# Row maxima split on GpSimd, value results stored as they are and normalised in routing, in a transformer layer's kernel

### What is the reference?

```python
x = layernorm(x_in); y = layernorm(x) * w + b
q, k, v = y @ wq, y @ wk, y @ wv                     # 16 heads of 16
weights = softmax(q @ k.T / 4 + causal, axis=-1)     # 128 (batch, head) pairs, 1024 x 1024
x1 = x_in + x + concat(weights @ v) @ wo
h = layernorm(x1)
gates = softmax(h @ w_red @ normalised(wg).T); idx = argmax(gates)      # 8 experts
out = x1 + (gelu(h @ W1[idx] + b1[idx]) @ W2[idx] + b2[idx]) * max(gates)
```

### What does the change do?

In attention the maxima are split by GpSimd before they are turned, as four small operations over 128 partitions (three parts and a part of zeros); two bf16 multiplications with the identity turn them, as entries m0 and m1 of the second pass's steps, ScalarE copies them out of PSUM, and one DMA writes the three rows. The value results are no longer turned back: ScalarE copies them out of PSUM as before, and they are stored to memory with their sums, not normalised. One pair's sums are loaded, inverted by VectorE and stored while a later group runs. In routing the unturned results and the inverted sums, repeated over each head's 16 rows, are loaded into the memory of the query and key stacks, whose last loads are over by then, and VectorE multiplies them into the operand of wo; the first four chunks are loaded during the last group. The order of the steps is a new string: S is a step of the second pass, F one of the first, W a weighing of values. The query parts lie by head and half in memory, so that a stack's load takes 12 DMAs in place of 18, and there are three stacks in place of four. PSUM of the product with wo has two buffers in place of one.

```diff
+def feed_views(feed, n):
+
+
+    slot, part = (GROUPS + n % FEEDS // 2) % STACKS, n % 2
+    views = []
+    for stack in (feed["kst"][:, slot].rearrange("p h n -> p (h n)"),
+                  feed["qst"][:, slot].rearrange("p a h n -> p (a h n)")):
+        views.append(stack.bitcast(F32)[:, part * DK * CH:(part + 1) * DK * CH].rearrange("p (k n) -> p k n", k=DK))
+    return views
+
+
+def load_attention(eng, feed, n):
+
+    at, rs = feed_views(feed, n)
+    tokens = slice(n % 2 * CH, (n % 2 + 1) * CH)
+    for k in range(DK):
+        heads = feed["attn"][n // 2 + k * B].rearrange("(h w) n -> h w n", w=VW)
+        eng.dma_start(at[:, k], heads[:, 0:HD, tokens]).then_inc(feed["at_in"][n % FEEDS], 16)
+        inverse = feed["inverse"][n // 2 + k * B, :, tokens].rearrange("h (x n) -> h x n", x=1)
+        eng.dma_start(rs[:, k], inverse.broadcast_to([H // 2, HD, CH])).then_inc(feed["at_in"][n % FEEDS], 16)
...
+def load_sums(eng, tail, pair):
+
+    for half in range(2):
+        wait(eng, tail["oT_out"][half], 32 * (pair + 1))
+    wait(eng, tail["rsum_ready"], pair - 1)
+    heads = tail["attn"][pair].rearrange("(h w) (b n) -> h w b n", w=VW, n=GH * HD)
+    eng.dma_start(tail["sums"][:, pair % 2], heads[:, HD]).then_inc(tail["sums_in"], 16)
+
+
+def inverted(eng, tail, pair):
+
+    wait(eng, tail["sums_in"], 16 * (pair + 1))
+    wait(eng, tail["rsum_out"], 16 * (pair - 1))
+    eng.reciprocal(tail["rsum"][:, pair % 2], tail["sums"][:, pair % 2]).then_inc(tail["rsum_ready"], 1)
+
+
+def store_inverted(eng, tail, pair):
+
+    wait(eng, tail["rsum_ready"], pair + 1)
+    eng.dma_start(tail["inverse"][pair].rearrange("h (b n) -> (h b) n", n=GH * HD), tail["rsum"][:, pair % 2]
+                  ).then_inc(tail["rsum_out"], 16)
...
+PATTERN = ("FSFSSFSWSFSSWFSSSFWSFSSFWSFSSFSWSFSSWFSSFSWSSFSFSWSSFSFSWSFS"
+           "SFSWSFSSFSWSFSW")
+STREAM = [(0, 0, 1), (0, 1, 1), (0, 2, 1), "m1", (0, 3, 1), (1, 0, 1), (1, 1, 1), (1, 2, 1), (1, 3, 1), (2, 0,
+          2), (2, 2, 1), (2, 3, 1), (3, 0, 4), (4, 0, 1), (4, 1, 1), (4, 2, 1), (4, 3, 1), (5, 0, 1), (5, 1,
+          1), (5, 2, 1), (5, 3, 1), (6, 0, 1), (6, 1, 1), (6, 2, 1), (6, 3, 1), (7, 0, 1), (7, 1, 1), (7, 2,
+          1), (7, 3, 1), (8, 0, 1), "m0", (8, 1, 1), (8, 2, 1), (8, 3, 1), (9, 0, 1), (9, 1, 1), (9, 2, 1),
+          (9, 3, 1), (10, 0, 2), (10, 2, 2), (11, 0, 4)]
+OWNER = {"m0": 1, "m1": 0}
+ITEM_ORDER = [0, 5, 1, 20, 4, 7, 3, 2, 13, 14, 15, 19, 21, 6, 18, 10, 12, 11, 17, 8, 16, 9]
+LEAD, LAG = 22, 2
...
+            def store(group, half):
+
+                wait(sp, oT_ready, 2 * group + half + 1)
+                rows = slice(group % 2 * GH * VW, (group % 2 + 1) * GH * VW)
+                sp.dma_start(attn_dram[group // 2, rows, half * CH:(half + 1) * CH], oT[:, half]
+                             ).then_inc(oT_out[half], 16)
...
+            load_v(0)
+            for half in range(2):
+                if OWNER["m%d" % half]:
+                    load_max(0, half)
+            for group in range(GROUPS):
+                if not OWNER["m1"]:
+                    load_max(group, 1)
+                if group:
+                    store(group - 1, 1)
+                if group + 1 < GROUPS:
+                    wait(sp, pv_done, NU * group)
+                    load_v(group + 1)
+                if group + 2 < GROUPS:
+                    load_stack(sp, stacks, group + 2)
+                if group % 2 == 0 and group:
+                    load_sums(sp, tail, group // 2 - 1)
+                if group % 2 and group > 1:
+                    store_inverted(sp, tail, group // 2 - 1)
+                if group == GROUPS - 1:
+                    sp.wait_ge(pv_done, NU * group)
+                    sp.wait_ge(tail["rsum_out"], 16 * (PAIRS - 1))
+                    for n in range(EAGER):
+                        load_attention(sp, feed, n)
+                        if n < RESIDUALS:
+                            load_residual(sp, feed, n)
+                store(group, 0)
+                if group + 1 < GROUPS:
+                    for half in range(2):
+                        if OWNER["m%d" % half]:
+                            load_max(group + 1, half)
+            store(GROUPS - 1, 1)
...
+            def split_max(group, half):
+
+                done, n = 3 * (2 * group + half), 2 * group + half
+                m, rest = mneg[:, group % 2, half], mrest[:, half]
+                p1, p2, p3 = (mparts[:, half, part] for part in range(PARTS))
+                wait(pool, drained, group * NI + HALF_DONE[half] + 1)
+                pool.tensor_copy(p1, m).then_inc(m_chain, 1)
+                pool.wait_ge(m_chain, done + 1)
+                pool.tensor_tensor(rest, m, p1, ALU.subtract).then_inc(m_chain, 1)
+                pool.wait_ge(m_chain, done + 2)
+                pool.tensor_copy(p2, rest).then_inc(m_chain, 1)
+                pool.wait_ge(m_chain, done + 3)
+                pool.tensor_tensor(p3, rest, p2, ALU.subtract).then_inc(m_split, 1)
...
+            def turned_max(group, half):
+
+                number = NUMBER[group, "m%d" % half]
+                wait(act, step_ready, number + 1)
+                wait(act, m_in[half], 16 * group)
+                act.activation(mT[:, half], psum[0:PARTS * GH * CT, 4 + number % SB, 0:P], ACT.Copy
+                               ).then_inc(step_taken, 1)
...
+            def turn_max(group, half):
+                number = NUMBER[group, "m%d" % half]
+                wait(pe, m_split, 2 * group + half + 1)
+                wait(pe, step_taken, number + 1 - SB)
+                flat = mparts[:, half].rearrange("p a m -> p (a m)")
+                for c0 in range(0, 4 * GH * CT, STRIP):
+                    mm = pe.matmul(psum[c0:c0 + STRIP, 4 + number % SB, 0:P], flat[:, c0:c0 + STRIP], identb[:, :],
+                                   start=True, stop=True)
+                mm.then_inc(step_ready, 1)
...
+            for n in range(EAGER, NCH):
+                wait(sp, aT_ready, n + 1 - FEEDS)
+                if n == EAGER + 3:
+                    store_inverted(sp, tail, PAIRS - 1)
+                if n // 2 == B - 1:
+                    sp.wait_ge(tail["rsum_out"], 16 * PAIRS)
+                load_attention(sp, feed, n)
+                wait(sp, x1_ready, n + 1 - RESIDUALS)
+                load_residual(sp, feed, n)
+                if n == EAGER + 1:
+                    load_sums(sp, tail, PAIRS - 1)
...
+            def weighted(n):
+                if absent(n):
+                    return
+                wait(dve, feed["at_in"][n % FEEDS], 64 * (n // FEEDS + 1))
+                at, rs = feed_views(feed, n)
+                wait(dve, wo_ready, n - 1)
+                dve.tensor_tensor(aT[:, n % 2], at, rs, ALU.mult).then_inc(aT_ready, 1)
```

More of the change, by code:

```diff
@@ L83, in load_stack @@
         for k in range(times):
[L84 to L89, removed]
@@ L90, in load_stack @@
-        row += times * HD
+            eng.dma_start(qst[row:row + HD, slot].rearrange("e a h n -> e (a h) n"),
+                          qparts[part, pair, group % 2].rearrange("x e n -> e x n")).then_inc(stack_in[slot], 16)
+            eng.dma_start(kst[row:row + HD, slot], kparts[k, pair, heads].rearrange("(h e) n -> e h n", e=HD)
+                          ).then_inc(stack_in[slot], 16)
+            row += HD
+def feed_views(feed, n):
[5 more added lines that the diff above has]
+    return views
@@ L555 @@
[L555 to L574, removed]
@@ new lines, with whose, number_steps @@
+STREAM = [(0, 0, 1), (0, 1, 1), (0, 2, 1), "m1", (0, 3, 1), (1, 0, 1), (1, 1, 1), (1, 2, 1), (1, 3, 1), (2, 0,
[4 rows of a table added]
+OWNER = {"m0": 1, "m1": 0}
+ITEM_ORDER = [0, 5, 1, 20, 4, 7, 3, 2, 13, 14, 15, 19, 21, 6, 18, 10, 12, 11, 17, 8, 16, 9]
+LEAD, LAG = 22, 2
+PLACE, INVERT, EARLY = 3, 2, 11
+def whose(entry, group):
+    return group + OWNER.get(entry, 0)
+def number_steps():
+    number = {}
+    for group in range(-1, GROUPS):
+        for entry in STREAM:
+            owner = whose(entry, group)
+            if 0 <= owner < GROUPS and (group >= 0 or entry in OWNER):
+                number[owner, entry] = len(number)
+    return number
@@ L588, in attention @@
+NUMBER = number_steps()
+LAST_STEP = {n: [e for e in STREAM if e not in OWNER and e[0] == n][-1] for n in range(NU)}
+HALF_DONE = {half: max(ITEM_ORDER.index(k) for k in range(NI) if ITEMS[k][0] // CT == half) for half in range(2)}
+def attention(nc, psum, c, stacks, vrows, feed, tail, experts, resident, experts_in):
     qparts, kparts, qst, kst, stack_in = stacks
@@ L626, in owner @@
[L626 to L633, removed]
+        m_chain, m_split, pad_set = sem("m_chain"), sem("m_split"), sem("pad_set")
+        step_ready, step_taken = sem("step_ready"), sem("step_taken")
+        masked, pv_done, oT_ready = sem("masked"), sem("pv_done"), sem("oT_ready")
         block = ctx.enter_context(nc.Block())
[L637 to L640, removed]
@@ L642, in _ @@
         @block.sync
```

(181 more changed lines are left out.)

456 lines of the change are left out of this document (183 added, 273 removed).

### What does the profiler show before the change?

One profiled execution on the slowest core, in us unless ns is written; L12 is line 12 of the kernel. 1 busy time (PEld: TensorE's weight loads), 2 busy tenths in 40 slices (PEclk: granted clock), 3 DMA queues, 4 the chain that ended last, 5 costly groups with the idle time before them and its releaser, 6 DMA issues. The chain is left out here.

```text
span 1628.0 us, 52036 instructions
## 1 busy us (share of the span) xinstructions
PE 1487.6 (91%) x21195; PEld 935.1 (57%) x21195; DVE 1210.7 (74%) x2771; ACT 974.8 (60%) x1836; POOL 404.5 (25%) x580
## 2 busy tenths in 40 slices
PE   4999849989999999999999999999699939999997
PEld 2656523444545455454545454544388838999996
DVE  5888848877989899989898988888176754555553
ACT  4777514666777777777777777777422205555553
POOL 3222401211212121212222121212145551222222
PEclk9999968999999999999999999999798969999998
DMA  6898595567374646455555556460255522222220
GB/s 163 275 289 281 169 200 100 111 131 129 60 96 68 87 69 95 74 78 78 87 75 75 81 81 88 61 95 23 70 157 189 164 89 73 68 73 70 73 69 26
DMA packets 229453, 176.63 MB, mean 108 GB/s; under 512 B 73053, under 2 KB 210654, under 8 KB 229088
## 3 DMA queue, kind: packets, MB, share of 16 engines
q1 hardware_dynamic: 198544, 145.86, 44.0%
q10 hardware_dynamic: 24144, 10.52, 3.5%
q0 software_dynamic: 6528, 16.92, 2.8%
HBM read 103.99 MB, written 69.49 MB: 107 GB/s over the span
## 5 line engine op out<-in xcount | busy, mean ns | idle before, releaser
L745 ACT ACTIVATE pT<-psum 128x512 f32<-128x512 f32 (+2 forms) x1248 | 633.5, 571 | 274.1 <-PE psum L894 269.8
L784 DVE CUSTOM_DVE_ANT_0 masked_row<-psum,causal 128x896 bf16<-128x896 f32 (+3 forms) x512 | 501.8, 1020 | 60.1 <-PE psum L857 57.7
L894 PE MATMUL psum<-qst,kst 99*32 99x512 bf16 (+3 forms) x6144 | 434.1, 330 | 23.9 <-DMA qst<-mparts 13.3
L857 PE MATMUL psum<-kst,qst 96*32 96x512 bf16 (+3 forms) x6144 | 407.3, 334 | 22.3 <-DVE oT L835 18.3
L716 POOL TENSOR_SCALAR_AFFINE_SELECT pT<-pT 128x512 f32<-128x512 f32 x256 | 162.5, 635 | 737.2 <-ACT pT L745 737.2
L913 PE MATMUL psum<-pT,vst 128*32 128x512 f32 (+3 forms) x3072 | 319.9, 488 | 1.6 <-POOL pT L716 1.5
L894 PEld LDWEIGHTS psum<-qst,kst 99*32 99x32 bf16 x6144 | 157.3, 96 | 240.3 <-ACT pT L745 100.0
L857 PEld LDWEIGHTS psum<-kst,qst 96*32 96x32 bf16 x6144 | 160.8, 97 | 162.2 <-issue 41.9
L782 DVE TENSOR_REDUCE mneg<-psum 128x4 f32<-128x512 f32 (+2 forms) x192 | 195.6, 1043 | 35.6 <-PE psum L862 30.9
L1510 PE MATMUL psum<-hT_m,w1t 128*128 128x128 f32 x1152 | 141.6, 277 | 0.0
L1523 PE MATMUL psum<-w_sb,gT 128*128 x576 | 136.3, 380 | 0.0
(11 more groups left out here) (143 smaller groups left out, 1576.1 us busy)
## 6 DMA issues: line engine op xcount, KB each, us to landing
qst<-qparts SPq DMA_DIRECT2D x384, 64.0 KB, 4.4
kst<-kparts SPq DMA_DIRECT2D x192, 128.0 KB, 4.9
qparts<-parts SPq DMA_DIRECT2D x32, 384.0 KB, 4.5
kparts<-parts SPq DMA_DIRECT2D x32, 384.0 KB, 6.1
rows_m<-dealt SPq DMA_DIRECT2D x72, 130.0 KB, 2.1
xt<-L_attn_x_in SPq DMA_DIRECT2D x16, 512.0 KB, 5.3
xz_dram<-xz SPq DMA_DIRECT2D x16, 512.0 KB, 3.3
vrows<-vsb SPq DMA_DIRECT2D x32, 256.0 KB, 5.3
```

What stands on the lines that cost most here:

```text
L745: act.activation(pT[:, n % 3, h0:h0 + nh, 0:cols], psum[:, 4 + s % SB, 0:nh * cols].rearrange("p (h n) -> p h n", h=nh), ACT.Exp, scale=HD ...
L784: dve.tensor_tensor_reduce(masked_row[:, buf, 0:cols], flat[:, 0:cols], causal[:, S - cols:S], -1.0, 3e38, ALU.add, ALU.min, dst).then_inc ...
L857: mm = pe.matmul(buf[c0:c0 + STRIP, at0 + t0:at0 + t1], q[:, c0:c0 + STRIP], kst[0:KROWS, b, h, t0:t1], start=True, stop=(t1 < cols or til ...
L894: mm = pe.matmul(psum[c0:c0 + STRIP, 4 + s % SB, a * cols:(a + 1) * cols], kst[0:MROWS, g, h0 + a, j * P + c0:j * P + c0 + STRIP], qst[0:M ...
```

### How fast was the old version?

| what | value |
|---|---|
| time, median of 3 runs | 1622.72 us (1619.64 to 1626.62) |
| the profiled execution's own time | 1630.04 us |
| its span | 1628.0 us |
| TensorE (PE) busy | 1487.6 us, 91% |
| VectorE (DVE) busy | 1210.7 us, 74% |
| ScalarE (ACT) busy | 974.8 us, 60% |
| GpSimd (POOL) busy | 404.5 us, 25% |
| PE busy in 285 to 1120 us, inside attention | 808.8 of 835 us |
| DVE busy there | 734.5 us |
| ACT busy there | 612.3 us |
| PE busy in 1120 to 1300 us, attention's end and routing | 156.7 of 180 us |
| DVE busy there | 102.7 us |

### What was expected?

TensorE was taken to set attention's pace and VectorE to be routing's chain. 1,622.7 - 65 (attention) + 19 (routing's multiplication) - 8 (routing's start) = 1,569, stated as 1,575 us, 1,540 to 1,612 in 8 of 10.

### What happened to the run time?

Faster: a run takes 4.6% less time than it did.

| what | before | after |
|---|---|---|
| time, median | 1621.93 us (4 runs) | 1550.95 us (4 runs, 1540.76 to 1555.46) |
| ratio | 1 | 0.9541 (0.9512 to 0.957) |
| the profiled execution's own time | 1630.04 us | 1550.24 us |
| its span | 1628.0 us | 1548.5 us |

A forecast was written before the change was run, and what follows sets the result against it.

The forecast's parts named there:

- attention's term: In attention: 65 us less, from 30 us of TensorE's work and waits of 25 and 10 us taken back.
- the order of steps: Whole kernel: a new order rarely gives all its slack back, so 1,569 us was raised to 1,575.
- the waits for the exponentials: In attention: TensorE's 100.0 us of waits stay, as ScalarE gains two small copies and loses nothing.
- TensorE's transposes: In attention: eight float transposes a group go, 0.12 us each, 1 us a group, 30 us over 32 groups.
- VectorE's relief: In attention: VectorE loses about 3.5 us a group; TensorE regains 25 of 39.2 us and 10 of 21.9 us.
- VectorE has slack: In attention: TensorE sets the pace, vector and scalar engine have slack, though TensorE still stops for them.
- 6 us of caution: Whole kernel: added to the summed 1,569 us, giving 1,575, because a new order rarely returns all its slack.
- strongest way to slower: In attention: TensorE stops 2 us a group for GpSimd's split, no waits return, 1,668 us; slower at all: 0.10.
- Routing's multiplication: In routing: VectorE, the chain, gets a 128x1024 float multiplication a chunk, 1,223 ns; 16 cost 19 us.
- Routing's start: At routing's start: the wait for loads (8.3 us of TensorE) and the transposes behind it go, 8 us less.

### Why the prediction came close, and which steps missed

The time forecast was 1,575 us (1,540 to 1,612); measured were 1,551. Direction and stage were right: attention gained, routing lost. The main cause of the gain is that attention's groups of four heads fell from 28.21 to 25.56 us. Of these 2.65 us TensorE's eight transposes are 0.75; the rest needs two things together, 2.8 us less of VectorE's work in each group (24.9 became 22.1 us) and a new order of steps. With VectorE's work of before added to the changed kernel a group takes 27.76 us and the kernel 1,623.2, the time before the change. With the order of before in the changed kernel a group takes 30.41 us. With 2.2 us of VectorE's work left out of the kernel before, in its own order, a group takes 27.74 us. What the new order alone would give the kernel before is not shown.

The two profiled executions lie 79.5 us apart, a little more than the medians. In them attention took 86 us less where 65 were forecast, routing 8.5 more where 19 were, its start 2 more where 8 less were, the projections 5 less where nothing was. That the total came within 24 us is in part luck: the misses in routing and at its start cancelled each other, and attention's term, 21 us short, left out both the order of steps, without which a group takes 4.9 us more, and the waits for the exponentials, which fell most.

**TensorE's transposes: right, a quarter too dear.** The eight float transposes of value results a group were priced at 0.12 us each in the stream, 30 us in all. Put back alone they lengthen a group by 0.75 us, 0.094 us each, 24 us over 32 groups, and the kernel by 25 us. The Trainium skill's page "TensorE: Matmul & The Clock Gate", in Part 4 on the transpose, gives about 275 ns for a 128x128 bf16 transpose within a kernel. The trace agrees as to the record (287 ns, float); what a group pays is a third of it.

**VectorE's relief: the term that was mis-sized.** The forecast took it from what TensorE was seen to wait for: 25 us of the 39.2 behind the maxima and 10 of the 21.9 behind a DMA, 35 in all. With VectorE's work added again to the changed kernel a group takes 2.2 us more, 70 us over 32 groups. With 2.2 us of work left out of the kernel before, in its old order, a group takes 0.47 us less, 15 us. So the relief has no price apart from the order it works in, and 35 us lies between the two. The 70 us are rather too high: the added work is 3.2 us a group, where the change took 2.8 away, and it holds a buffer that TensorE needs. That VectorE has slack was too simple: it was busy 24.9 of 28.2 us, but work added to the changed kernel's 22.1 of 25.6 still lengthened the group by two thirds of itself. The shares don't add up to 2.65 us a group (2.20 and 0.75 are 2.95), and how they overlap was not separated.

**The waits for the exponentials: predicted to stay, they halved,** from 100.0 to 50.5 us. ScalarE did as much work in attention as before. With VectorE's relief alone in the old kernel and old order they stayed (68.5 us where 71.0 were), and with VectorE's work put back in the new order they stayed low (29.4 in the same stretch of 680 us). With the order of before in the changed kernel they were 56.6 us in that stretch, in fewer groups, and 88.6 with one of the turns moved as well; the changed kernel has 33.6. So neither VectorE's relief nor the new way to split brings them down without the new order.

**The order of steps stood in the sum with nothing but 6 us of caution; it decides between gain and loss.** The changed kernel with the old order takes 1,702.2 us, 151 more, slower than the kernel before. The forecast's strongest way to slower, TensorE stopping 2 us a group until GpSimd has split the maxima, is what happens there, with 2.4 us. In the new order the last item of a group is filled at the end of the group before, three more items stand ahead of the turn, and the wait is gone. With the stop taken out of the old order by a later turn, 1,683.2 us are still measured. What stands out in that run are GpSimd's selects waiting behind its split (18.3 us of TensorE's waits in 680), steps that wait for exponentials (88.6), and clock lost after stops (0.97 on average in that stretch, where the changed kernel has 1.00). How much each has of the loss was not separated, nor was the new order tried with the old way to split and turn.

**Routing's multiplication: 19 us forecast, 8.5 measured.** The multiplication of the unnormalised results in routing costs VectorE 1.22 us a chunk as forecast, 19.5 us in all (the forecast's 16 times 1.223 are 19.6, written as 19), but VectorE's chain wasn't the whole loop. A chunk's deviation waits on GpSimd, which first sends four blocks of rows of an earlier chunk (5 us) and takes up the deviation as soon as they are out, before the change and after. A good half of the multiplication lies in the shadow of that sending: VectorE's wait for the power of the deviation, which GpSimd computes, fell from 35.1 to 24.0 us over 16 chunks. 19.5 less these 11.1 are 8.4 us, about what routing lost. The sending itself has also grown, as some issues take 1.27 us in place of 0.96; why was not looked into.

**Routing's start: 8 us less forecast, 2 us more measured.** The wait for loads did go, but the blocks meet at a barrier, and SyncE was late to it: it issued 20 early loads, at up to 2.5 us each, before the last stores. With two chunks early in place of four the stretch from the last weighing to the first addition is 11.7 us, where it was 19.7 before and 21.8 after the change. The 8 us were there, and the kernel takes 1,534.5 us with them.

That the projections took 5 us less was not forecast, and no run here says why.

### What carries over to other kernels?

Where one engine is 97% busy and another 88% in the same rhythm, the waits seen in the trace do not price relief of the second: its worth hangs on the order of steps. Here 3.2 us of VectorE's work, added, cost 2.2 us a group in the new order, while 2.2 us taken away gained 0.5 in the old one. An order tuned for one division of the work has to be made anew when a step moves to another engine that takes its work in order; put the step's consumer some items behind its producer. Loads pulled ahead of a barrier are free only while the queue that issues them still arrives in time; start with the few that the next stage needs first.

### What did the runs show of the hardware?

- Short stops of TensorE cost clock. In the changed kernel with the old order TensorE stood from about 648.1 to 650.5 us; the granted clock was 0.95 in 650 to 652 us and 0.50, the lower of its two levels (1.2 of 2.4 GHz), in 652 to 654, where a weighing that began at 651.7 us took 1.83 us in place of 1.03. In 320 to 1000 us the mean clock of that run was 0.96, of the changed kernel's 1.00. The Trainium skill's page "TensorE: Matmul & The Clock Gate", Part 1, puts the lower level down to an idle TensorE; these rows agree, as the fall follows the stop, with TensorE at work again.
- SyncE's issue of one load took 0.5 to 0.6 us for the first seven early loads (1050.6 to 1054.9 us in the changed kernel), and 0.6 to 2.5 us, 1.5 on average, for the eleven behind them (1055.0 to 1072.1 us); the store behind the last load took 2.0 us, where the last store with two chunks early took 0.33. The issue itself becomes work, and in order.
